# First token halves of channel blocks 0 and 1 computed between the transposes of tiles 5 to 8

### What is the reference?

```python
ln = _layernorm(x)                                    # x: (2, 8192, 1024)
xz = einsum('bld,ed->ble', ln, W_in)                  # 1024 -> 2 * 2048 channels
xs, z = xz[..., :2048], xz[..., 2048:]
xc = silu(causal_conv4(xs, conv_w) + conv_b)          # 4 taps, per channel
a  = softplus((xc @ W_x.T)[..., :32] @ W_dt.T + b_dt)
x  = x + _layernorm((xc * a * silu(z)) @ W_out.T + ln)
h  = _layernorm(x)                                    # then 4 experts, top 1:
y  = gelu(h @ W1[e] + b1[e]) @ Wo + bo + h            # 1024 -> 4096 -> 1024
x  = x + _layernorm(_layer_norm(y, ln_gamma, ln_beta))
```

### Which lines change?

TensorE's first part becomes a function of its own, `pe_start`: the first token half of blocks 0 and 1 is computed between the transposes of tiles 5 to 8, and the second halves follow. The order of the ten groups in the PSUM banks (`first_uses`), ScalarE's order and VectorE's waits follow from that. VectorE takes tile 7's statistics before it copies tile 5, and tile 8's before it copies tile 7. ScalarE copies tile 4 before it normalises tile 5. GpSimd issues the second to sixth weight tile at other points.

```diff
+    first_uses = ((0, 0), (0, 1), (0, 3), (1, 0), (1, 1), (1, 3), (0, 2), (0, 4), (1, 2), (1, 4))
     def use(g, j):
+        if g < 2:
+            return first_uses.index((g, j))
         return 5 * g + j if g < 16 else 80 + 4 * (g - 16) + j
...
-                if 2 <= i <= 6:
-                    load_win(i - 1)
-                if i == 7:
+                if i in (3, 4, 6):
+                    load_win(1 + (3, 4, 6).index(i))
+                if i == 8:
                     g.dma_start(out=T["wx"][:].rearrange("p (k f) -> p k f", f=64),
                                 in_=dr["w_x_t"][:]).then_inc(S["smallw"], 16)
+            load_win(4)
+            load_win(5)
...
-            for i in range(5):
-                pe_ln_transpose(t, i)
+            pe_start(t)
             for gs in range(32):
-                pe_xs(t, gs)
+                if gs >= 2:
+                    pe_xs(t, gs)
...
-                pe_z(t, gs)
+                if gs >= 2:
+                    pe_z(t, gs)
...
+        def pe_start(t):
+            for i in range(5):
+                pe_ln_transpose(t, i)
+            t.wait_ge(WINS[0], 16)
+            t.wait_ge(S["tev_act"], 3)
+            t.wait_ge(S["tev_ve"], 2)
+            mix_group(t, 0, 0, 0, 1, 3)
+            mix_group(t, 0, 1, 0, 4, 512)
+            pe_ln_transpose(t, 5)
+            t.wait_ge(WINS[1], 16)
+            mix_group(t, 0, 3, 1, 4, 512)
+            pe_ln_transpose(t, 6)
+            t.wait_ge(WINS[2], 16)
+            mix_group(t, 1, 0, 2, 1, 3)
+            mix_group(t, 1, 1, 2, 4, 512)
+            pe_ln_transpose(t, 7)
+            t.wait_ge(WINS[3], 16)
+            mix_group(t, 1, 3, 3, 4, 512)
+            pe_ln_transpose(t, 8)
+            t.wait_ge(S["tev_act"], 5)
+            t.wait_ge(S["tev_ve"], 4)
+            for gs in range(2):
+                mix_group(t, gs, 2, 2 * gs, 516, 512)
+                mix_group(t, gs, 4, 2 * gs + 1, 516, 512)
...
-                if gs == 0:
-                    for i in range(5, 9):
-                        pe_ln_transpose(t, i)
-                    t.wait_ge(S["tev_act"], 5)
-                    t.wait_ge(S["tev_ve"], 4)
                 mix_group(t, gs, 2, r % 6, 516, 512)
...
-            for i in range(10):
-                if i < 9:
-                    stats_x(i)
-                if i % 2 == 0 and i >= 2:
-                    evac_ln(i - 1)
+            for i in range(9):
+                stats_x(i)
+                if i == 2:
+                    evac_ln(1)
+                if i == 4:
+                    evac_ln(3)
+                if i == 7:
+                    evac_ln(5)
+            evac_ln(7)
...
-            for i in range(10):
-                if i < 9:
-                    norm_x(i)
+            for i in range(4):
+                norm_x(i)
                 if i % 2 == 1:
                     evac_ln(i - 1)
+            norm_x(4)
+            evac_ln(4)
+            norm_x(5)
+            act_halo(s, 0)
+            act_xs_half(s, 0, 0)
+            norm_x(6)
+            act_z(s, 0, 0)
+            norm_x(7)
+            evac_ln(6)
+            act_halo(s, 1)
+            act_xs_half(s, 1, 0)
+            norm_x(8)
+            act_z(s, 1, 0)
+            evac_ln(8)
             s.wait_ge(S["cst"], 32)
+            act_xs_half(s, 0, 1)
+            act_z(s, 0, 1)
             for gs in range(33):
-                if gs < 32:
-                    act_xs(s, gs, after)
+                if gs == 1:
+                    act_xs_half(s, 1, 1)
+                if 2 <= gs < 32:
+                    act_xs(s, gs)
...
+                if gs == 1:
+                    act_z(s, 1, 1)
```

More of the change, by code:

```diff
@@ L226, in build, with xs_use, z_use @@
     ohs = T["ohs"][:].rearrange("p (t e) -> p t e", e=4)
+    first_uses = ((0, 0), (0, 1), (0, 3), (1, 0), (1, 1), (1, 3), (0, 2), (0, 4), (1, 2), (1, 4))
     def use(g, j):
+        if g < 2:
+            return first_uses.index((g, j))
         return 5 * g + j if g < 16 else 80 + 4 * (g - 16) + j
+    def xs_use(g, half):
+        return use(g, half + 1 if g < 16 else half)
+    def z_use(g, half):
+        return use(g, half + 3 if g < 16 else half + 2)
     def win_read(r):
         gs, kind = divmod(r, 2)
-        if gs < 16:
-            return use(gs, 4 if kind else 2) + 1
-        return use(gs, 3 if kind else 1) + 1
+        return (z_use(gs, 1) if kind else xs_use(gs, 1)) + 1
     def width(s):
@@ L630, in pe_xs @@
             if gs < 16:
-                if gs == 0:
-                    t.wait_ge(S["tev_act"], 3)
-                    t.wait_ge(S["tev_ve"], 2)
                 mix_group(t, gs, 0, r % 6, 1, 3)
                 mix_group(t, gs, 1, r % 6, 4, 512)
-                if gs == 0:
-                    for i in range(5, 9):
-                        pe_ln_transpose(t, i)
-                    t.wait_ge(S["tev_act"], 5)
-                    t.wait_ge(S["tev_ve"], 4)
                 mix_group(t, gs, 2, r % 6, 516, 512)
@@ L850, in dve @@
                     v.wait_ge(S["xc_act"], p + 1)
-                    v.wait_ge(S["mix_act"], use(p, 5 if p < 16 else 4))
+                    v.wait_ge(S["mix_act"], z_use(p, 1) + 1)
                     v.tensor_mul(yv[:, p % 16, 1024 * (p // 16):1024 * (p // 16 + 1)], xc[p % 3][:],
@@ L988, in dve_conv @@
             s16 = gs % 16
-            last = use(gs, 3 if gs < 16 else 2)
             if gs >= 2:
@@ L997, in dve_conv @@
                     if tap == 0:
-                        v.wait_ge(S["mix_act"], last - 1 + hf)
+                        v.wait_ge(S["mix_act"], xs_use(gs, hf) + 1)
                         v.tensor_scalar_mul(o, src, wcol).then_inc(S["cv_tap"], 1)
@@ L1212, in act @@
                                  bias=T["conv_b"][:, p % 16:p % 16 + 1]).then_inc(S["xc_act"], 1)
[L1213 to L1220, removed]
+                if gs == 1:
+                    act_z(s, 1, 1)
+                if 2 <= gs < 32:
+                    s.wait_ge(S["pz_ve"], gs - 1)
+                    act_z(s, gs, 0)
+                    act_z(s, gs, 1)
                 if 9 <= 8 + gs <= 16 and (8 + gs) % 2 == 0:
@@ L1302, in act, with act_halo, act_xs_half, act_z @@
                 final_rstd(tile, 4, 1).then_inc(S["nrm2_act"], 1)
[L1304 to L1308, removed]
+        def act_halo(s, gs):
+            q = use(gs, 0)
+            s.wait_ge(S["mix_pe"], q + 1)
+            s.copy(xs[gs % 2][:, 1:4], PS[q % 4][:, 0:3]).then_inc(S["mix_act"], 1)
+        def act_xs_half(s, gs, j):
+            q = xs_use(gs, j)
+            s.wait_ge(S["mix_pe"], q + 1)
+            if j == 1 and gs < 16:
+                s.copy(T["tails"][:, 4 * gs:4 * gs + 3], PS[q % 4][:, 509:512])
+            s.copy(xs[gs % 2][:, 4 + 512 * j:4 + 512 * (j + 1)], PS[q % 4][:]).then_inc(S["mix_act"], 1)
+        def act_z(s, gs, j):
+            q = z_use(gs, j)
+            s.wait_ge(S["mix_pe"], q + 1)
+            s.activation(sz[gs % 2][:, 512 * j:512 * (j + 1)], PS[q % 4][:], AF.Silu).then_inc(S["mix_act"], 1)
+        def act_xs(s, gs):
+            s.wait_ge(S["cv_ve"], 2 * (gs - 1))
             if gs < 16:
-                q = use(gs, 0)
-                s.wait_ge(S["mix_pe"], q + 1)
-                s.copy(dst[:, 1:4], PS[q % 4][:, 0:3]).then_inc(S["mix_act"], 1)
-            else:
[L1314 to L1320, removed]
+                act_halo(s, gs)
+            else:
+                s.copy(xs[gs % 2][:, 1:4], T["tails"][:, 4 * (gs - 16):4 * (gs - 16) + 3])
+            act_xs_half(s, gs, 0)
+            act_xs_half(s, gs, 1)
         def act_softplus(s, u):
```

### Where does the old version spend its time?

The page is one execution under the profiler, slowest core; times in us unless marked ns, Lnnn a source line. Parts: engine busy times, 40 slices in busy tenths (PEclk is TensorE's granted clock), DMA queues, the critical chain, the costliest instruction groups (busy, mean ns, idle before and its releaser), DMA issues.

```text
span 1025.2 us, 18420 instructions; the slowest of 8 cores (1004.1 to 1025.2 us)
## 1 busy us (share of the span) xinstructions
PE 922.6 (90%) x6373; PEld 542.9 (53%) x6373; DVE 646.1 (63%) x1690; ACT 495.2 (48%) x934; POOL 221.7 (22%) x385
## 2 busy tenths in 40 slices
PE   2799999899989999923899999999999999999991
PEld 1344444344434445512788888888886444444440
DVE  4598677578766888781466666666661320366974
ACT  4466454477876674220356555555554000173942
POOL 4232211111112222217011111111114111224530
PEclk9899999899999999965899999999999999999996
DMA  9767566465529645416077777777768958987651
GB/s 229 159 123 154 73 95 113 72 104 87 88 45 174 176 122 157 134 60 184 12 117 118 123 121 115 118 122 125 122 112 150 275 85 127 171 222 219 202 188 61
DMA packets 54099, 134.67 MB, mean 131 GB/s; under 512 B 7988, under 2 KB 16308, under 8 KB 54007
## 3 DMA queue, kind: packets, MB, share of 16 engines
q0 software_dynamic: 41568, 102.37, 54.2%
q1 hardware_dynamic: 12440, 31.14, 10.5%
HBM read 180.50 MB, written 20.99 MB: 197 GB/s over the span
## 4 chain that ended last, share of the span: by engine, by line
PE 80%; DVE 6%; issue 5%; ACT 5%; DMA 1%; POOL 1%; another core or an unknown queue 0%; DVEq 0%; SPq 0%; POOLq 0%; ACTq 0%
PE ps L786 24%; PE ps L623 22%; PE ps L578 11%; PE ps L687 10%; PE ps L592 5%; PE ps L771 2%; ACT junk L1280 1%; PE ps L677 1%; DMA x<-x_loc 1%; DVE acc L1002 1%; PE ps L757 1%; PE ps L662 1%; ACT Y L1296 1%; PE ps L708 1%; PE ps L614 1%
## 5 line engine op out<-in xcount | busy, mean ns | idle before, releaser
L623 PE MATMUL ps<-lnT,win 128*128 128x512 bf16 (+1 forms) x1152 | 238.0, 363 | 7.0 <-issue 3.7
L1353 ACT ACTIVATE h<-ps,b1w 128x256 f32 (+1 forms) x352 | 157.3, 447 | 157.0 <-PE ps L786 99.0
L623 PEld LDWEIGHTS ps<-lnT,win 128*128 128x128 bf16 x1152 | 102.2, 99 | 133.0 <-issue 23.3
L786 PE MATMUL ps<-xsT,wc 128*128 128x256 bf16 (+1 forms) x1440 | 136.5, 255 | 0.0
L1002 DVE SCALAR_TENSOR_TENSOR acc<-xs,conv_w,acc 128x512 f32<-128x512 bf16 x192 | 129.9, 747 | 0.0
L786 PEld LDWEIGHTS ps<-xsT,wc 128*128 128x128 bf16 x1440 | 123.2, 98 | 11.6
L1123 DVE COPY wc<-wq 128x512 bf16 x360 | 99.7, 298 | 35.3 <-PE ps L786 7.9
L687 PE MATMUL ps<-wout,y 128*128 128x512 bf16 x512 | 115.9, 379 | 0.0
L578 PE MATMUL ps<-wq,h 128*128 128x512 bf16 x512 | 110.7, 379 | 0.0
L786 PE MATMUL ps<-xsT,wd 128*128 128x256 bf16 x720 | 105.0, 272 | 2.3 <-ACT h L1353 0.5
L1280 ACT ACTIVATE junk<-Y,fsc 128x1024 bf16<-128x1024 f32 x28 | 31.9, 1139 | 143.7 <-DVE fsc L984 140.0
(11 more groups left out here) (183 smaller groups left out, 1132.6 us busy)
## 6 DMA issues: line engine op xcount, KB each, us to landing
wq<-w_t POOLq DMA_DIRECT2D x60, 512.0 KB, 6.3
x<-x_loc SPq DMA_DIRECT2D x32, 512.0 KB, 5.9
win<-w_in_t POOLq DMA_DIRECT2D x64, 256.0 KB, 4.5
x_tok<-x SPq DMA_DIRECT2D x16, 512.5 KB, 9.5
wq<-wo_t POOLq DMA_DIRECT2D x16, 512.0 KB, 6.6
h<-wo_t POOLq DMA_DIRECT2D x7, 1024.0 KB, 18.4
wout<-w_out_t POOLq DMA_DIRECT2D x8, 512.0 KB, 6.8
ln_tok<-ln SPq DMA_DIRECT2D x16, 256.0 KB, 3.8
```

Of the source, the lines that this page charges most:

```text
L623: ins = t.matmul(PS[q % 4][:, 0:n], win[slot][:, 128 * k:128 * (k + 1)], lnT[:, k, c0:c0 + n], start=(k == 0), stop=(k == 7))
L786: ins = t.matmul(ps_slot(s), wc_place(g, s)[:, 128 * k:128 * (k + 1)], xs_slot(s)[:, 4 * kh + k, :], start=(kh == 0 and k == 0 and s < 7), ...
L1353: s.activation(h[:, bass.ds(v + hrow(m), width(w))], ps, AF.Gelu, bias=T["b1w"][:, 32 * w + m:32 * w + m + 1]).then_inc(S["g_act"], 1)
```

### What were the times without the change?

| what | value |
|---|---|
| time, median of 3 runs | 1028.71 us (1025.96 to 1029.64) |
| span of the profiled execution, slowest of 8 cores | 1025.2 us |
| spans of the 8 cores in it | 1004.1 to 1025.2 us |
| PE busy | 922.6 us, 90% of the span |
| DVE busy | 646.1 us, 63% |
| ACT busy | 495.2 us, 48% |
| PE busy, 20 to 30 us | 5.50 us of 10 |
| PE busy, 30 to 40 us | 4.91 us of 10 |
| PE busy, 40 to 50 us | 10.00 us of 10 |
| DVE busy, 50 to 60 us | 9.88 us of 10 |

### What happened to the run time?

Change in run time: -0.64%.

The kernel after takes 1021.98 us (median of 7 runs), the one before 1028.11 us (median of 7 runs); the ratio is 0.9936 with a 95% interval of 0.991 to 0.9963, about 6.6 us less by the ratio. Runs in a disturbed state of the chip, two of the seven of the kernel after among them, stand in the medians but not in the ratios.

The account below looks back on a forecast made before the run. TensorE's waits for normalised tiles bound the first 53 us; an earlier start (about 2.5 us), filled holes and the clock end the last four groups at 44 us, not 52.55. This 8.5 us gain gives 1020 us, 8 in 10 between 1014 and 1027.

Parts of the forecast that it names:

- tile 4's late copy: Before the first group: TensorE stands 3.74 us because ScalarE normalises tile 5 before it copies tile 4 (22.41 us).
- tile 7's late statistics: VectorE sat 6.89 us before tile 5's copy with tile 7's statistics queued behind it, so tiles 7 and 8 came late.
- the forecast 8.5 us: Last four groups of the start: expected to end at 44 us, a gain of 8.5 us, between cases of 5 and 11.
- TensorE then works almost without a gap, so the gain should reach the end: After the start: TensorE has almost no waits left, so the 8.5 us gained should show in the kernel's time.
- The earlier start: First group: about 2.5 us removed before it because tile 4's copy goes first, start near 21.0 us.
- The holes between the transposes: Most of TensorE's holes there are filled by three groups and a halo, leaving four of the last stretch's seven groups.
- The clock: First stretch: stays low until about 40.6 us (groups end 47.5 us), or rises near 27 us (end near 42 us).
- the forecast 44: End of the last four groups in us, with some waits for weights and normalisation expected; 52.55 us before.
- a fast group: A 512-column group on TensorE at the high clock level: about 1.75 us, against 3.4 us at the low one.
- The way to a slower end: VectorE's convolution of block 0 starts later behind tile 8's and 9's statistics, holding up eight blocks: 1034 us; slower 0.05.

### Why the prediction held, and which step failed

Forecast were 1020 us (1014 to 1027) and faster by over 0.5% as the likeliest; measured were 1021.98 us and a ratio of 0.9936. The time lies in the range. The account named the right delays, tile 4's late copy and tile 7's late statistics, but its last step, that TensorE's lead reaches the end, failed, and the close hit is in part luck: TensorE came 10.8 us ahead instead of the forecast 8.5 us and gave 3.8 us back.

**The main cause.** The new order of copies and statistics is by itself enough for the measured gain; the groups moved between the transposes add 2.05 us at W_x (below) on top of it and nothing that the times resolve. With tile 4 copied ahead of tile 5's normalisation and tile 7's statistics taken ahead of tile 5's copy, and no group moved, the kernel took 1020.64 us against 1027.11 us for the kernel before alongside, ratio 0.9933 against the whole change's 0.9936. At the start of block 1's product with W_x (mean of eight cores) this order alone is 4.9 us ahead of the kernel before, the whole change 7.0 us. The order's halves add up there: VectorE's 2.8 us, ScalarE's 2.2 us. The chain is the same in both kernels: tile 8 is transposed earlier (29.84 us with the order alone, 31.43 us with the whole change, 34.11 us before), so block 0's second half and with it VectorE's convolution come earlier, its second tap at 36.54 us with the order alone and at 36.26 us with the whole change, 40.97 us before.

**"TensorE then works almost without a gap, so the gain should reach the end": the step that failed.** TensorE came to tile 9's transposes at 40.10 us instead of 50.86, 10.8 us earlier, more than the forecast 8.5. It then waited 2.45 us for block 1's last bank and, on six of the eight cores, 0.85 us a step later; on the other two the clock fell behind the first wait, and 16 products took 5.30 us instead of 3.61 us. So it was 7.0 us ahead at block 1's product with W_x, and 6.4 us at the end of the output projection. ScalarE emptied that bank late because it stood 4.69 us ahead of tile 10's normalisation, whose statistics VectorE takes behind block 0's convolution; VectorE was busy for 15.9 of the 16 us from 36 to 52 us (at 44 to 46 us for 2.00 us of 2, TensorE for 0.47). With tile 10's statistics moved ahead of the convolution the wait of 2.45 us went, a wait of 2.1 us came a step later behind tile 11's normalisation, and W_x gained 0.7 us. Whether VectorE's amount of work holds TensorE up here, or only the place of these normalisations ahead of the emptying in ScalarE's order, stays open. Past W_x the step held for long: the lead was the same 7.0 us at channel block 15's product. The waits ahead of W_x are why the moved groups, which put TensorE 45.92 - 40.10 = 5.8 us further ahead at tile 9, keep 2.05 us of it at W_x, 0.8 us at the end of the output projection, and nothing that the timing resolves.

**The earlier start.** Forecast for the first group was about 2.5 us, from tile 4's copy going first; measured 22.80 - 20.57 = 2.2 us on the mean of the cores. This step was right.

**The holes between the transposes.** That the moved groups fill them was right; that the filling is needed for the gain was not. The moved groups in the old order brought 3.4 us at W_x and a ratio of 0.9952 (0.9934 to 0.997), which overlaps the new order's: on top of the new order they brought 2.05 us at W_x. So they pay more where the old order leaves long holes, and 1.35 us of their 3.4 us is what the new order brings anyway.

**The clock.** The forecast left open whether it rises near 27 us or not before 40 us; products came at the fast spacing from 24.85 us, and the four last groups ended at 40.37 us, not at the forecast 44. The size of a fast group was right: four took 7.08 us, 1.77 us each, for the forecast 1.75. The clock's own share, measured with twelve filler products in the old holes and nothing else changed, is at least 1.7 us at W_x, ratio 0.9981 (0.9965 to 0.9997): the fillers held the fast level on three cores of eight, and on these it was 2.5 us.

**The way to a slower end.** Feared was that block 0's convolution starts later and VectorE holds up eight blocks, 1034 us. The convolution started 4.7 us earlier, so there was no loss; but statistics that stood behind it on VectorE did hold TensorE up, through ScalarE and in two steps, and took back part of the gain. The fear named the right engine.

What stays open: whether the 0.8 us that the moved groups keep at the end of the output projection reach the end. The interval of the whole change contains that of the order alone. Nor were the weight tiles' other issue points on GpSimd tried alone; in the kernel after TensorE waited 0.23 us for a weight tile on the slowest core.

The Trainium skill, "Perfetto Trace Analysis", section "Optimization Strategies", says that when the matmul engine is idle waiting for other engines, one should "optimize those engines that are blocking the critical path". The runs agree: two reorderings on the engines that TensorE waited for gave 4.9 us at W_x; moving TensorE's own work on top of them gave 2.05 us.

### What carries over to other kernels?

Before filling an engine's holes with other work, ask what releases the work behind the holes: here two neighbours' queues each held a ready instruction behind one that waited, and the two swaps gave 4.9 of the 7.0 us at W_x. Follow an early arrival two steps on, to the engine that must empty the banks; a lead of TensorE is worth only what the slowest of its followers can use. Moments read from every core's trace and averaged tell parts of 2 us apart that whole times of 1020 us don't; read them core by core too, as the clock can fall on some cores and hold on others.

### What did the hardware show that was not expected?

The granted clock of the kernel before reads 1.00 in the window of 20 to 30 us, while 16 products, half of them of 3 columns, took 3.79 us from 23.50 us: that is the spacing of the low level (1.2 GHz), 0.43 us for 512 columns, as at 38 to 40 us, where the column reads 0.50. So early in the span the spacing of the products tells the level and that column does not. The level can be lost again: with the order alone the eight transposes at 29.84 us took 0.62 us, the fast time, and at 32 to 34 us the granted clock was 0.50, after a wait of 2.83 us and little work around it; with the filler products it stayed at 1.00 from 28 to 42 us on the slowest core, but was 0.50 at 38 to 40 us on core 1. And one wait can end either way: behind the same 2.45 us in the kernel after the clock fell on two cores (16 products in 5.30 us on core 6) and held on six (3.61 us on core 0). The Trainium skill, "TensorE: Matmul & The Clock Gate", section "What's actually happening", says that "the default state is throttled, and activity releases the throttle"; the traces agree: eight transposes took 1.04 us at 18.23 us in the kernel after and 0.61 us at 26.58 us, with nearly unbroken work from 20.42 us on in between.
